# ScalarE sums the squares of the projected keys, and VectorE forms the late low halves of the shared expert

## The edit

A `KV` job's ScalarE part gets one `Square` activation per key tile between the copy of the keys and the high half of the values. It reads the keys in PSUM, writes a bfloat16 tile that nobody reads, and adds up the squares in a float32 column (`k_square`). VectorE's `bn_stats` of the keys go. The chains take the context keys' variance as the sum times 1/128 plus epsilon; the early chain runs the moments on 10 columns and the reciprocal root on all 16, the late chain is that one operation and the reciprocal root. In the expert part the low halves of the shared units from step 6 on are made by VectorE, with a semaphore of their own, and GpSimd makes those of steps 0 to 5 alone.

```diff
@@ -182,7 +182,8 @@
     yield wait(nc.vector.scalar_tensor_tensor(out=tmp[3], in0=tmp[1], scalar=0.25, in1=tmp[1], op0=ALU.mult, op1=ALU.mult))
     yield wait(nc.vector.scalar_tensor_tensor(out=tmp[3], in0=tmp[2], scalar=1.0 / n, in1=tmp[3], op0=ALU.mult, op1=ALU.add))
     yield wait(nc.vector.tensor_tensor(tmp[3], tmp[3], eps, ALU.add))
-    yield from rsqrt(nc, rstd, tmp[3], tmp[2], wait)
+    if rstd is not None:
+        yield from rsqrt(nc, rstd, tmp[3], tmp[2], wait)
 
 
 def attention_block(nc, a, x1_dram, inv_smooth, slots, w_split):
...
@@ -413,7 +414,9 @@
         bent = sb("bent", [P, ST, 4, D], F32)
         keyed = sb("keyed", [P, 2, ST, 4], F32)
         raw_k = sb("raw_k", [P, CT, D], F32)
-        stats = sb("stats", [P, 10 + CT, 6], F32)
+        stats = sb("stats", [P, 10, 6], F32)
+        square = sb("square", [P, CT, D], BF16)
+        k_square = sb("k_square", [P, CT], F32)
         st_a = sb("st_a", [P, 10 + CT], F32)
         st_b = sb("st_b", [P, 10 + CT], F32)
         st_c = sb("st_c", [P, 10 + CT], F32)
...
@@ -701,6 +704,8 @@
                     r = rows_of(t0)
                     o = w[0:r, 0:n * 2 * D].rearrange("p (t n) -> p t n", n=2 * D)
                     nc.scalar.activation(raw_k[0:r, t0:t0 + n, :], o[:, :, 0:D], ACT.Copy)
+                    for t in range(t0, t0 + n):
+                        nc.scalar.activation(square[0:r, t, :], o[:, t - t0, 0:D], ACT.Square, accum_out=k_square[0:r, t:t + 1])
                     nc.scalar.activation(v_hi[0:r, vp, ST + t0:ST + t0 + n, 0:D], o[:, :, D:2 * D], ACT.Copy).then_inc(kv_evac, 1)
                 elif kind == "ST":
                     tokens = slice(j * P, (j + 1) * P)
...
@@ -792,7 +797,8 @@
         LATE_CHAIN_STEP = 3
         Q_STEPS = 2
         MAG_STEPS = (7, 10)
-        STAT_STEPS = 2 * (1 + MOMENT_STEPS)
+        EARLY_STEPS, LATE_STEPS = 1 + (MOMENT_STEPS - RSQRT_STEPS) + 1 + RSQRT_STEPS, 1 + RSQRT_STEPS
+        STAT_STEPS = EARLY_STEPS + LATE_STEPS
         class DVE(Body):
             def __init__(self, dve):
                 self.dve = dve
...
@@ -876,6 +882,8 @@
                                                    in1=v_hi[:, vp, j, 0:D], op0=ALU.mult, op1=ALU.subtract).then_inc(free, 1)
                     for i, c in enumerate(SLICES):
                         last = nc.vector.bn_stats(stats[:, j * 5 + i, :], raw_self[:, j, c:c + D])
+                    if j == ST - 1:
+                        last.then_inc(stat_step, 1)
                 elif kind == "KV":
                     t0, n = KV_TILES[j]
                     r = rows_of(t0)
...
@@ -883,10 +891,6 @@
                     o = w[0:r, 0:n * 2 * D].rearrange("p (t n) -> p t n", n=2 * D)
                     nc.vector.tensor_tensor(v_lo[0:r, vp, ST + t0:ST + t0 + n, :], o[:, :, D:2 * D],
                                             v_hi[0:r, vp, ST + t0:ST + t0 + n, 0:D], ALU.subtract).then_inc(free, 1)
-                    for t in range(t0, t0 + n):
-                        last = nc.vector.bn_stats(stats[0:r, 10 + t, :], raw_k[0:r, t, :])
-                    if j in (2, len(KV_TILES) - 1):
-                        last.then_inc(stat_step, 1)
                     if j == 2:
                         self.chain = self.norm_self()
                 elif kind == "ST":
...
@@ -925,23 +929,32 @@
                                                    op0=ALU.mult, op1=ALU.add).then_inc(free, 1)
                 jobs.step()
 
+            def key_variance(self, half):
+
+                lo, hi = CHAIN_COLS[half]
+                lo = max(lo, 10)
+                return nc.vector.tensor_scalar(st_d[:, lo:hi], k_square[:, lo - 10:hi - 10], 1.0 / D, EPS, ALU.mult, ALU.add)
+
             def norms(self, row, half, after_mean=None):
 
                 lo, hi = CHAIN_COLS[half]
-                dve, base = self.dve, row * STAT_STEPS + half * (STAT_STEPS // 2)
-                n = [1]
+                dve, base = self.dve, row * STAT_STEPS + half * EARLY_STEPS
+                n = [1 - half]
 
                 def wait(ins):
                     n[0] += 1
                     ins.then_inc(stat_step, 1)
                     dve.wait_ge(stat_step, base + n[0])
-                dve.wait_ge(stat_step, base + 1)
-                for _ in moments(nc, stats[:, lo:hi], D, mean[:, lo:hi], rstd[:, lo:hi],
-                                 [x[:, lo:hi] for x in (st_a, st_b, st_c, st_d)], eps_w[:, lo:hi], wait):
-                    if after_mean and n[0] >= 5:
+                if half == 0:
+                    dve.wait_ge(stat_step, base + 1)
+                    yield from moments(nc, stats[:], D, mean[:, 0:10], None, [x[:, 0:10] for x in (st_a, st_b, st_c, st_d)],
+                                       eps_w[:, 0:10], wait)
+                yield wait(self.key_variance(half))
+                for _ in rsqrt(nc, rstd[:, lo:hi], st_d[:, lo:hi], st_c[:, lo:hi], wait):
+                    if after_mean:
                         next(after_mean, None)
                     yield
-                assert n[0] * 2 == STAT_STEPS
+                assert n[0] == (EARLY_STEPS, LATE_STEPS)[half]
 
             def bend(self):
 
...
@@ -1254,6 +1267,7 @@
                 nc.vector.memset(v_lo[:], 0.0).then_inc(p_free, RING)
                 nc.vector.memset(stats[:], 0.0).then_inc(init_done, 1)
                 nc.vector.memset(eps_x[:], EPS).then_inc(o_free, 1)
+                nc.vector.memset(k_square[:], 1.0)
                 nc.vector.memset(x_mean[:], 0.0).then_inc(x1_stored, 16)
                 nc.vector.memset(raw_k[:], 0.0).then_inc(init_done, 1)
                 dve.wait_ge(init_done, 2)
...
@@ -1384,12 +1399,15 @@
         stored = sem("e_stored")
 
         NORM_STEPS = 1 + MOMENT_STEPS + 1
+        SCATTER_STEP = 6
         shared_before = [sum(1 for kind, _, _ in STEPS[:s] if kind == "shared") for s in range(NS + 1)]
 
         def wait_split(engine, s):
 
-            if STEPS[s][0] == "shared":
+            if STEPS[s][0] == "shared" and s < SCATTER_STEP:
                 engine.wait_ge(h_split, shared_before[s] + 1)
+            elif STEPS[s][0] == "shared":
+                engine.wait_ge(h_split_late, shared_before[s] + 1 - SCATTER_STEP)
             else:
                 engine.wait_ge(b_split, STEPS[s][1] + 1)
 
...
@@ -1693,6 +1711,11 @@
                     dve.wait_ge(h_hi_done, s + 1)
                     nc.vector.tensor_tensor(h_lo[:, s % 2, :], hT, h_hi[:, s % 2, :], ALU.subtract).then_inc(b_split, 1)
 
+                def shared_lo(s):
+                    dve.wait_ge(h_hi_done, s + 1)
+                    nc.vector.tensor_tensor(h_lo[:, s % 2, :], h_f[:, s % 2, :], h_hi[:, s % 2, :], ALU.subtract)\
+                        .then_inc(h_split_late, 1)
+
                 def take_group(r, s):
 
                     dve.wait_ge(down_done, s + 1)
...
@@ -1784,6 +1807,8 @@
                         assign()
                     if s >= 1 and STEPS[s - 1][0] == "shared" and STEPS[s - 1][2] == FC - 1:
                         take_group(STEPS[s - 1][1], s - 1)
+                    if STEPS[s][0] == "shared" and s >= SCATTER_STEP:
+                        shared_lo(s)
                     if STEPS[s][0] == "block":
                         if s + 1 < NS:
                             hidden(s + 1)
...
@@ -1822,9 +1847,9 @@
                                         pattern=[[-1, P]], channel_multiplier=1).then_inc(tables_made, 1)
 
                 for s in range(NS):
-                    if STEPS[s][0] == "shared":
+                    if s < SCATTER_STEP:
                         hidden_lo(s)
-                    if s == 6:
+                    if s == SCATTER_STEP:
                         pool.wait_ge(slot_done, 1)
                         for t in range(TT):
                             pool.wait_ge(xr_done, t + 1)
```

More of the change, by code:

```diff
@@ L1141, in body @@
                     if proj and k == KEY_STEP:
-                        pool.wait_ge(stat_step, self.pq * STAT_STEPS + STAT_STEPS // 2)
+                        pool.wait_ge(stat_step, self.pq * STAT_STEPS + EARLY_STEPS)
                         self.key_terms()
@@ L1375, in experts_block @@
         h_split = sem("e_h_split")
+        h_split_late = sem("e_h_split_late")
         hT_done = sem("e_hT_done")
```

## The computation

```python
x = x + tanh(g_xattn) * xattn(layernorm(x), ctx)      # x: (8, 256, 256), ctx: (8, 1601, 256)
x = x + tanh(g_ffn) * ffn(layernorm(x))

def xattn(h, cond):                                   # g = 8 groups of 2 heads, d = 128
    h = ln(h)
    q, k, qx = [ln(fp8_linear(h, w).reshape(..., d)) for w in (wq, wk, wqx)]
    v = fp8_linear(h, wv)
    kx, vx = split(cond @ w_kv_x.T)                   # 1601 tokens, 8 groups of 128 each
    kx = ln(kx.reshape(b, 1601, g, d))                # mean and variance over d
    cat = concat([gqa(q, k, v), gqa(qx, kx, vx)])     # softmax attention, self and cross
    return fp8_linear(cat / proj_smooth, wproj)

def ffn(x):                                           # top 1 of 8 experts, and a shared expert
    routed = down[e](up[e](xr) * silu(gate[e](xr)))   # xr: the token times its router score
    shared = (silu(x @ gate_s) * (x @ up_s)) @ down_s
    return shared + routed
```

## Baseline

| what | value |
|---|---|
| time, median of 3 runs | 3710.53 us |
| profiled execution: its time, its span | 3698.06 us, 3696.3 us |
| TensorE matmul, busy | 2926.5 us (79%) |
| VectorE, busy | 3083.6 us (83%) |
| ScalarE, busy | 2114.7 us (57%) |
| GpSimd, busy | 1313.7 us (36%) |
| mean granted clock of TensorE | 0.949 |

### Its profile

The page is one execution under the profiler, slowest core; times in us unless marked ns, Lnnn a source line. Parts: engine busy times, 40 slices in busy tenths (PEclk is TensorE's granted clock), DMA queues, the critical chain, the costliest instruction groups (busy, mean ns, idle before and its releaser), DMA issues. The chain is left out here.

```text
span 3696.3 us, 81865 instructions
## 1 busy us (share of the span) xinstructions
PE 2926.5 (79%) x27075; PEld 2121.2 (57%) x27075; DVE 3083.6 (83%) x8637; ACT 2114.7 (57%) x4696; POOL 1313.7 (36%) x1445
## 2 busy tenths in 40 slices
PE   0578878787878878787878878787878878888677
PEld 0356656565656656565656656565656656666454
DVE  6689888899979898889979888899979898988523
ACT  0356665566646665566646665566646666666222
POOL 2124343334423343334324433334324343334222
PEclk9899999999989999999989999999989999999898
DMA  5000000000000001000000000000000000000512
GB/s 195 29 9 17 17 26 27 17 17 26 20 24 17 17 26 33 10 17 26 20 24 17 17 26 27 16 17 26 20 24 17 17 26 23 17 12 19 185 58 78
DMA packets 83410, 115.56 MB, mean 31 GB/s; under 512 B 7328, under 2 KB 67616, under 8 KB 82208
## 3 DMA queue, kind: packets, MB, share of 16 engines
q1 hardware_dynamic: 81440, 105.86, 9.1%
q0 software_dynamic: 1536, 4.20, 0.3%
HBM read 83.54 MB, written 26.49 MB: 30 GB/s over the span
## 5 line engine op out<-in xcount | busy, mean ns | idle before, releaser
L1136 POOL TENSOR_TENSOR p_lo<-p_f,p_hi 128x512 f16<-128x512 f32 x448 | 530.2, 1184 | 1684.5 <-ACT p_hi L757 1683.8
L650 PE MATMUL o_ps<-v_hi,p_hi 128*128 128x129 f16 (+1 forms) x3840 | 720.3, 224 | 202.3 <-DVE p_lo L979 155.7
L652 PE MATMUL o_ps<-v_hi,p_lo 128*128 128x129 f16 (+1 forms) x3840 | 719.3, 224 | 0.0
L651 PE MATMUL o_ps<-v_lo,p_hi 128*128 128x128 f16 (+1 forms) x3840 | 717.8, 223 | 0.0
L703 ACT ACTIVATE raw_k<-work 128x256 f32<-128x256 f32 (+1 forms) x448 | 165.0, 368 | 871.8 <-PE work L560 871.3
L756 ACT ACTIVATE p_f<-score 128x512 f32<-128x512 f32 (+1 forms) x960 | 570.8, 595 | 27.8 <-PE score L631 16.5
L757 ACT ACTIVATE p_hi<-score 128x512 f16<-128x512 f32 (+1 forms) x960 | 577.5, 602 | 0.0
L560 PE MATMUL work<-wkv_hi,ctx_hi 128*128 128x256 f16 (+1 forms) x1664 | 480.2, 289 | 122.0 <-DVE selfT_lo L897 71.8
L650 PEld LDWEIGHTS o_ps<-v_hi,p_hi 128*128 128x128 f16 (+1 forms) x3840 | 382.1, 100 | 265.4 <-DVE p_lo L979 166.5
L910 DVE TENSOR_REDUCE mx<-work 128x1 f32<-128x834 f32 x512 | 508.4, 1013 | 6.6 <-DVE xt L831 3.4
L979 DVE TENSOR_TENSOR p_lo<-p_f,p_hi 128x512 f16<-128x512 f32 (+1 forms) x512 | 466.8, 912 | 24.3 <-ACT p_hi L757 13.5
(11 more groups left out here) (256 smaller groups left out, 6644.2 us busy)
## 6 DMA issues: line engine op xcount, KB each, us to landing
smooth<-inv_smooth SPq DMA_DIRECT2D x64, 256.0 KB, 3.4
piece<-in_w_experts SPq DMA_DIRECT2D x64, 216.0 KB, 3.1
w_split<-piece_hi SPq DMA_DIRECT2D x64, 108.0 KB, 2.7
w_split<-piece_lo SPq DMA_DIRECT2D x64, 108.0 KB, 3.1
ctx_in<-in_ctxT SPq DMA_DIRECT2D x8, 833.0 KB, 4.5
w_stage<-in_w_self SPq DMA_DIRECT2D x8, 768.0 KB, 6.8
ctx_in<-in_ctxT SPq DMA_DIRECT2D x8, 768.0 KB, 4.5
ew_hi<-w_split SPq DMA_DIRECT2D x1, 6048.0 KB, 24.9
```

The costliest lines, as they stand in the source:

```text
L650: nc.tensor.matmul(o, ph, v_hi[0:r, ap, k, :], start=first and j in (0, 3), stop=False, skip_group_check=True)
L651: nc.tensor.matmul(o[:, 0:D], ph, v_lo[0:r, ap, k, :], start=False, stop=False, skip_group_check=True)
L652: last = nc.tensor.matmul(o, pl, v_hi[0:r, ap, k, :], start=False, stop=final, skip_group_check=True)
L1136: nc.gpsimd.tensor_tensor(p_lo[0:r, m % RING, :], p_f[0:r, m % RING, :], p_hi[0:r, m % RING, :], ALU.subtract).then_inc(plo_pool, 1)
```

## On the chip

New time over old: 0.9554, so faster.

The changed kernel took 3548.59 us (median of 3 runs, 3548.13 to 3549.53) against 3710.53 us: 161.9 us less, a ratio of 0.9554 with a 95% interval of 0.9527 to 0.9582. The two profiled executions, 3698.06 and 3548.13 us, are 149.9 us apart. The first load of the expert stage starts at 3313.94 us in place of 3452.26, so of the 150.2 us between their spans the attention part gave 138.3 and the expert stage 11.9.

A forecast was written before the change was run, and what follows sets the result against it. The prediction took VectorE, the busiest engine, to bound the attention loop: some 260 us saved less 120 and 50 us of waits, about 90 us net, plus about 9 and 5 us in the expert stage, giving 3608 us (3530 to 3685).

The forecast's parts named there:

- what goes from VectorE: Attention loop: 832 key statistics removed, about 195 us, and a shorter late chain, 64 us; together some 260 us saved.
- a shorter chain: Late chain on VectorE: moment steps dropped, one step gained by the early chain; 1.0 us net per body, 64 us saved.
- The squares: ScalarE, attention loop: 13 per body, tiles of two ready 0.6 us later; VectorE's waits grow 120 us plus 50 us.
- TensorE's waits for the low half of the values: Attention loop: these waits, 85.9 us at one line, follow VectorE and should neither grow nor shrink much.
- The net of the loop: Attention loop: VectorE's savings of some 260 us less its added waits leave about 90 us less.
- The expert stage: Shared units run under GpSimd's scatter, about 9 us; last low half no longer follows the gathers, about 5 us.
- The way to end slower: Attention loop: square with sum costs ScalarE nearer 0.7 us, VectorE's new waits some 400 us, time about 3780 us; slower 0.11.

The follow-up runs named there:

- the attention part alone: The changed kernel with the expert stage put back as before, all low halves of the shared units on GpSimd: 3564.34 us, 146.8 us less than before.

## Afterwards

### Why the prediction was right in its number and wrong in its reasons

The forecast was 3608 us, between 3530 and 3685, faster with a chance of 0.84. The time, 3548.59 us, lies inside, but the sum behind the forecast missed the main cause, and it came close by luck.

**The main cause is the place of two products in VectorE's work, not the work that left VectorE.** VectorE runs a chain of small operations in each body of the loop that turns statistics into scales, and between them eight products of the query tiles. The change also lets the products begin later in that chain, so that two of them, 0.35 us each, leave step 8 of the body's 15 steps. The kernel before with that move alone took 3588.97 us, 129.0 us less than before on the same chip. The whole change with only the two products put back took 3659.05 us, 52.0 us less than before, where the whole change gave 161.9 us. The prediction did not name this part of the diff at all; it is the condition `n[0] >= 5` that goes, so that the products begin only in the loop of the reciprocal root. Nor did it use the longest of TensorE's waits in the trace before, 155.7 us for the low half of the probabilities, which fell to 80.7.

**How the move pays.** Behind step 8 VectorE subtracts for tile 10 of the probabilities, to form their low half, and TensorE needs that next. At that moment GpSimd subtracts for tile 11. When GpSimd began first, VectorE's operation ended only after GpSimd's: a product lasted 1.13 us in place of 0.35 in the kernel before, and the subtraction 1.64 us in place of 0.69 with the products put back. When VectorE began first, GpSimd's operation was the longer one. With the two products out of the way VectorE comes first, and TensorE's median stall falls from 2.1 us to 0.8 us with the move alone and 0.6 us in the changed kernel. That the meeting itself costs was shown by leaving the two products in and making GpSimd wait until VectorE is done: 3583.49 us, 134.5 us under before and so 82 us better than without that wait. That is three quarters of the 110 us that the move is worth in the changed kernel (161.9 - 52.0); the other 28 us may be the products' own time, which no run tried alone. In the kernel before, the meeting was seen in the trace and not removed by itself. The Trainium skill, "GPSIMD Engine Reference", section 1 (Specifications), says that GpSimd shares its SBUF interfaces with VectorE, with contention when VectorE's instruction has two inputs in SBUF. Both operations that were stretched here have two, so the trace agrees.

**What the stall costs twice.** In the kernel before, TensorE's clock was granted below full speed in the 3.5 us behind this stall in 44 of the 63 bodies that run this chain; in the changed kernel in 12, and with the two products moved alone in 14. Of stalls close to 2.1 us, 23 of 40 were followed by a lowered clock; of the 40 stalls of 0.6 to 0.8 us in the other two kernels none was, and the 12 and 14 bodies there are among those with waits of over 3 us. In one body of the kernel before the clock fell to half behind a stall of 2.13 us, and VectorE then waited 1.12 and 1.55 us for the next two tiles of values; with the move those waits were 0 and 0.21 us. An estimate for the move alone: the stalls of the 63 bodies sum to 154 us before and 94 us with it, 60 us less. The mean granted clock rose from 0.949 over 3696.3 us to 0.965 over 3587.2 us, so 63 us less of full clock were withheld (188.5 and 125.6 us). Together these are some 120 us; measured were 129 us. The Trainium skill, "TensorE: Matmul & The Clock Gate", section "What's actually happening", names two levels, 1.2 and 2.4 GHz. The trace agrees: the projections start 0.22 us apart behind the stall and 0.11 us apart later.

**The step that failed: "what goes from VectorE" was taken off the time.** The prediction set down 195 us for the 832 statistics of the keys, because VectorE was the busiest engine, and 64 us for a shorter chain. Leaving 11 of the 13 statistics per body out of the kernel before, 165 us by that price, gave 47.0 us: VectorE's busy time fell by 99.0 us, its waits for values grew by 60 us, and TensorE's wait for the probabilities stayed at 152.5 us (155.7 before). The price was itself high: a pair is done in 0.47 us, but it starts 0.08 us before the operation ahead of it has ended, so it adds 0.39 us, and all 832 some 163 us. Putting the statistics back into the changed kernel cost nearly 190 us, but that run cannot be read as their price, for they pushed VectorE's subtraction behind GpSimd's again (1.67 us long, stall 2.0 us). No run tried the shorter chain alone.

**The squares were sized about right in length and too high in price.** Two of them delay the high half of the values by 0.50 us; 0.6 us was forecast. Their price was forecast as 170 us of longer waits; without them the changed kernel took 3476.42 us, so they cost 73 us, and VectorE's wait for values was 77.5 us in place of 157.7. That this wait seemed to grow by only 13 us over the kernel before is the sum of two changes: the move shortens it (84.2 us with the move alone, 144.4 before), and the squares lengthen it. TensorE's waits for the low half of the values were to stay as they were; of the two, one fell from 85.9 to 36.9 us and the other rose from 70.5 to 124.5, so their sum did stay.

**The net of the loop** was forecast as 90 us: 260 us of work off VectorE, less 170 us of waits. On top of the move both terms were far smaller, and what is left of them is 18 us (161.9 - 129.0 - 15 for the expert part). Without the squares the kernel gained 234.7 us, so all that left VectorE was worth some 91 us there (234.7 - 129.0 - 15), and the squares took 73 us of them. In the kernel with the products put back the net is 37 us (52.0 - 15). The ratios behind these sums are known to some 10 us either way, so 18 and 91 us are rough. Errors of opposite sign, the work and the waits both far too high and the move left out, brought the forecast within 60 us.

**The expert stage** was forecast as 14 us. With the attention part alone the kernel took 3564.34 us, so by the times the expert part gave 15 us; the two traces show 11.9. By the chain about 10 us come from shared units that run under the scatter (the blocks' first matmuls start 84.6 us after the stage's first load, in place of 94.7) and only about 2 us at the end, where 5 had been set down: the last gather and its landing are the next thing there.

**The way to end slower** needed a square with its sum to cost ScalarE 0.7 us; it costs 0.25 us from start to start. That fear was unfounded. Its sum does not come out either: 400 us of new waits against the 260 and 14 us to be gained give about 3837 us and not 3780.

What stays open: how much of the 129 us is the shorter stall and how much the clock was estimated and not tried apart, since no run changed the one without the other.

### What to carry to other kernels

Before pricing a change by the busy time that it removes, look for the operation that another engine is waiting for, and ask what the change puts ahead of it or takes away; here two products of 0.35 us in the wrong step cost 129.0 us, and 704 statistics 47.0 us. Where VectorE and GpSimd both work on SBUF tiles, check in the timeline which of two neighbouring operations starts first, and try to let GpSimd wait when VectorE's result is the one needed next; here that gave 82 us. A run that puts removed work back can also put back a collision, so remove the same work from the kernel before as well.

### What the runs showed of the hardware that was not expected

- A VectorE operation that started 0.17 us after GpSimd's subtraction of 1.26 us lasted 1.64 us in place of 0.69, and one that started only 0.03 us after GpSimd's, with the statistics put back, 1.67 us; with VectorE 0.03 us ahead it lasted 0.69, and GpSimd's lasted 1.68 us in place of 1.16. The order of two starts this close decides which engine pays, and the trace shows the loss as a longer operation, with no idle time before it.
- A stall of TensorE of only 2.1 us was followed by a lowered clock in 23 of 40 bodies of the kernel before, one of 0.6 to 0.8 us in none of 40 in the changed kernel and in the one with the products moved, and one of 1.2 us in none of 40 with GpSimd held.
- An activation with an accumulated sum is two instructions, 272 and 205 ns at the median, that overlap: the next square started 0.25 us later.
